# Another order of loads and work at the beginning of a gated cross-attention block

**Profiler page.** One profiled execution on the slowest core, in us unless ns is written; L12 is line 12 of the kernel. 1 busy time (PEld: TensorE's weight loads), 2 busy tenths in 40 slices (PEclk: granted clock), 3 DMA queues, 4 the chain that ended last, 5 costly groups with the idle time before them and its releaser, 6 DMA issues.

```text
span 772.7 us, 10296 instructions
## 1 busy us (share of the span) xinstructions
PE 738.2 (96%) x3490; PEld 334.7 (43%) x3490; DVE 515.0 (67%) x774; ACT 408.4 (53%) x768; POOL 218.6 (28%) x327
## 2 busy tenths in 40 slices
PE   8869999999999999999999999999999999999995
PEld 5522343243233233233423332333544756468884
DVE  5769848956978878887797789771566222533765
ACT  4447868777767776875775867666211122222000
POOL 5332233214305414313321420010104631400444
PEclk9979999999999999999999999999999999999998
DMA  8782234316214513512331232005102565000011
GB/s 262 226 228 80 60 107 127 83 32 202 69 42 150 151 42 112 159 45 78 110 99 44 97 110 68 17 2 166 53 0 97 186 192 179 9 1 0 30 40 42
DMA packets 51891, 73.31 MB, mean 95 GB/s; under 512 B 7808, under 2 KB 42880, under 8 KB 51840
## 3 DMA queue, kind: packets, MB, share of 16 engines
q1 hardware_dynamic: 47248, 63.80, 28.3%
q0 software_dynamic: 2816, 8.46, 2.9%
q10 hardware_dynamic: 1776, 0.40, 0.3%
HBM read 45.04 MB, written 27.33 MB: 94 GB/s over the span
## 4 chain that ended last, share of the span: by engine, by line
PE 75%; DVE 13%; ACT 5%; issue 3%; DMA 2%; POOL 0%; SPq 0%; POOLq 0%; DVEq 0%; ACTq 0%
PE ps L1514 35%; PE ps L1667 12%; PE ps L1697 12%; PE ps L1639 10%; DVE negm L1161 7%; ACT hS L912 3%; PE ps L1509 2%; DVE bst L1039 2%; PE ps L1573 1%; PE ps L1653 1%; DMA w<-mTs 1%; DMA rows<-in_L_xattn_wq_dram 1%; PE ps L1568 1%; DMA w<-scrq 1%; DVE rows L1046 0%
## 5 line engine op out<-in xcount | busy, mean ns | idle before, releaser
L1161 DVE TENSOR_REDUCE negm<-ps 128x2 f32<-128x1024 f32 x256 | 303.6, 1221 | 72.3 <-PE ps L1639 64.9
L912 ACT ACTIVATE hS<-ps 128x512 f32<-128x512 f32 x512 | 280.7, 604 | 119.4 <-PE ps L1697 117.5
L1697 PE MATMUL ps<-w 98*128 98x512 bf16 x512 | 171.1, 386 | 10.7 <-DMA w<-mTs 5.8
L1639 PE MATMUL ps<-w 96*128 96x512 bf16 x512 | 154.5, 383 | 6.4 <-DVE negm L1161 4.5
L1667 PE MATMUL ps<-hS,mix 128*17 128x512 f32 x1024 | 134.7, 598 | 0.2
L1697 PEld LDWEIGHTS ps<-w 98*128 98x128 bf16 x512 | 44.0, 97 | 163.4 <-ACT hS L912 77.1
L1639 PEld LDWEIGHTS ps<-w 96*128 96x128 bf16 x512 | 47.6, 99 | 59.6 <-DVE negm L1161 11.9
L1361 DVE SCALAR_TENSOR_TENSOR ctxs<-qk,ps 128x512 f32<-128x512 f32 x32 | 22.0, 688 | 71.1 <-ACT qk L948 46.7
L948 ACT ACTIVATE qk<-ps 128x512 f32<-128x512 f32 x32 | 19.1, 597 | 75.8 <-PE ps L1514 72.4
L1514 PE MATMUL ps<-w,hS 128*128 x256 | 55.6, 379 | 0.0
L1514 PEld LDWEIGHTS ps<-w,hS 128*128 128x128 f32 x256 | 48.6, 190 | 7.0 <-issue 0.5
(11 more groups left out here) (215 smaller groups left out, 848.1 us busy)
## 6 DMA issues: line engine op xcount, KB each, us to landing
w<-scrq SPq DMA_DIRECT2D x32, 384.0 KB, 4.2
scrk<-mix SPq DMA_DIRECT2D x24, 256.0 KB, 2.2
scrq<-mix SPq DMA_DIRECT2D x16, 384.0 KB, 3.4
scrq<-mix SPq DMA_DIRECT2D x24, 256.0 KB, 2.5
w<-scrk SPq DMA_DIRECT2D x32, 192.0 KB, 2.9
w<-scrk SPq DMA_DIRECT2D x32, 128.0 KB, 3.0
w<-in_L_ffn_W_experts_dram SPq DMA_DIRECT2D x8, 512.0 KB, 8.1
mix<-scrf SPq DMA_DIRECT2D x4, 528.0 KB, 3.9
```

Of the source, the lines that this page charges most:

```text
L912: nc.scalar.activation(prob[:, kt % PROB_SLOTS, s % HG, :], slot_bank(("unit", u)), ACT.Exp, scale=SC).then_inc(s_exp, 1)
L1161: V.tensor_reduce(negm[:, gi % 2, h, 2 * t2:2 * t2 + 2], ps[:, bank:bank + 2, :], AX.X, ALU.max, negate=True).then_inc(s_re, 1)
L1639: last = MM(ps[:, bank + t, :], qs[0:STK, g, h, tt * P:(tt + 1) * P], ks[0:STK, g, h, :], start=True, stop=True)
L1697: MM(take(("unit", u)), ks[:, g, h, kt * P:(kt + 1) * P], qs[:, g, h, :], start=True, stop=True).then_inc(s_sT, 1)
```

**Starting point.**

| | before |
|---|---|
| time, median of 3 runs | 774.14 us (774.02 to 775.43) |
| profiled execution | 774.76 us, span 772.7 us |
| mean granted TensorE clock | 0.991 |
| TensorE busy | 738.2 us (96%) |
| VectorE busy | 515.0 us (67%) |
| ScalarE busy | 408.4 us (53%) |
| chain that ended last | TensorE 75%, VectorE 13%, ScalarE 5%, issue 3%, DMA 2% |

**Computes.**

```python
def attention(query, key, value):                      # L0_xattn_ref
    q = (query @ wq.T + bq).reshape(B, L, H, Dh).transpose(0, 2, 1, 3)
    k = (key @ wk.T + bk).reshape(B, L, H, Dh).transpose(0, 2, 1, 3)
    v = (value @ wv.T + bv).reshape(B, L, H, Dh).transpose(0, 2, 1, 3)
    attn = softmax(einsum('bhld,bhsd->bhls', q, k) / Dh ** 0.5)
    return einsum('bhls,bhsd->bhld', attn, v).transpose(0, 2, 1, 3).reshape(B, L, E)

x = x + tanh(g_xattn[0]) * attention(layernorm(x), ctx_1024, ctx_1024)
x = x + tanh(g_ffn[0]) * ffn(layernorm(x))             # self attention, shared net, routed experts
```

**Modification.** Instance 0 gets a branch of its own in SyncE's order: the keys' parts are stored, then the queries' first part, then the keys of group 0 are loaded, then the other query parts are stored and the queries of group 0 are loaded. Group 1 is loaded once group 0 is there. Groups 2 and 3 are loaded after the rows of maxima of group 0 and of group 1 have landed, and the next context and rows, and the next instance's stores, come behind that. The first value tile of instance 1 moves from `begin()` to between the pairs of maxima, VectorE's additions for it and its statistics of instance 1 come later, and TensorE runs 12 products without use before the first pair and 10 before the first unit.

```diff
-FILL = 24
+FILL, FILL_STACK, FILL_ROWS = 24, 12, 10
...
-    BEGIN = [[2, 3, 6, 7, 0, 1, 4, 5, 8, 9], [2, 3, 6, 7, 8, 0, 1, 4, 5, 9]]
+    BEGIN = [[2, 3, 6, 7, 0, 1, 4, 5, 8, 9], [2, 3, 6, 7, 0, 1, 4, 5, 8, 9]]
...
+                def queries(g):
+                    sp.dma_start(qs[0:STK, g], heads(scrq, NTERM, g)).then_inc(s_stk[g], 16)
...
-                if n < 2:
+                if n == 0:
+
+                    for part in range(NPART):
+                        put(1, part, ready[part])
+                    put(0, 0, ready[0])
+                    sp.wait_ge(s_scr[1], SCR[1])
+                    keys(0)
+                    put(0, 1, ready[1])
+                    put(0, 2, ready[2])
+                    sp.wait_ge(s_scr[0], SCR[0])
+                    queries(0)
+
+                    sp.wait_ge(s_stk[0], 64)
+                    keys(1)
+                    queries(1)
+
+                    for g in range(2, NG):
+                        sp.wait_ge(s_mrow, 16 * (g - 1))
+                        keys(g)
+                        queries(g)
+                    return
+                if n == 1:
...
             next_ctx(2)
             load_x(2)
             load_x(3)
-
-            sp.wait_ge(s_mrow, 16)
             stack(1)
...
             def begin_second():
-                for t in BEGIN[1][:4] + BEGIN[1][5:9]:
+                for t in BEGIN[1][:8]:
...
             begin_rest(0, 1)
             later_parts(1)
-            stats(1)
             begin_rest(0, 0)
             later_parts(0)
+            stats(1)
             dve.wait_ge(s_bv, 16)
             cross_values(0, 0)
             cross_values(0, 1)
-            cross_values(1, 0)
             for q in range(LEAD):
                 row_max(q)
-                if q == LEAD - 3:
+                if q == LEAD - 4:
+                    cross_values(1, 0)
+                if q == LEAD - 2:
                     cross_values(1, 1)
...
+            def fill(o, count):
+
+                for _ in range(count):
+                    MM(o[:, 0:2 * P], identb[:], identb[:].unsqueeze(1).to_broadcast([P, 2, P]), start=True, stop=True)
...
-                for t in BEGIN[1][:5]:
+                for t in BEGIN[1][:4]:
                     cross_tile(1, t)
...
                 if t == 0:
                     take(key)
+                    emptied(("proj", 1, 3))
...
-            second += [(second_value, 1, t) for t in range(2)]
-            between = {2: 2, 4: 1, 5: 1, 6: 1, 8: 1, 9: 1, 10: 1}
+            second += [(second_value, h, t) for h in range(2) for t in range(2)]
+            between = {2: 2, 3: 1, 4: 1, 5: 1, 6: 1, 8: 2, 9: 1, 10: 1}
+
+            fill(ps[:, 5, :], FILL_STACK)
...
+                        o = take(("unit", u))
+                        if u == 0:
+
+                            fill(o, FILL_ROWS)
                         if s == 0:
                             pe.wait_ge(s_mrow, (gi + 1) * 16)
-                        MM(take(("unit", u)), ks[:, g, h, kt * P:(kt + 1) * P], qs[:, g, h, :],
+                        MM(o, ks[:, g, h, kt * P:(kt + 1) * P], qs[:, g, h, :],
                            start=True, stop=True).then_inc(s_sT, 1)
```

More of the change, by code:

```diff
@@ L533, in put, with keys, heads @@
                         sp.dma_start(d_, p_[:, o, :].unsqueeze(1).to_broadcast([P, c, L])).then_inc(s_scr[0], 16)
-                ready = (s_p0, s_p1, s_spl)
-                if n < 2:
+                def keys(g):
+                    row = 0
+                    for terms in range(NPART, 0, -1):
+                        sp.dma_start(ks[row:row + terms * DH, g], heads(scrk, terms, g)).then_inc(s_stk[g], 16)
+                        row += terms * DH
+                def heads(scr, terms, g):
+                    return scr[par, 0:terms].rearrange("r (d h) t -> (r d) h t", h=NH)[:, g * HG:(g + 1) * HG]
+                def queries(g):
+                    sp.dma_start(qs[0:STK, g], heads(scrq, NTERM, g)).then_inc(s_stk[g], 16)
+                ready = (s_p0, s_p1, s_spl)
+                if n == 0:
[17 more added lines that the diff above has]
+                if n == 1:
                     for X in (1, 0):
@@ L543, in stack @@
                         put(1, part, ready[part])
[L545 to L552, removed]
                 for g in range(NG):
@@ L561, in stack @@
                         sp.wait_ge(s_scr[0], (n + 1) * SCR[0])
-                    sp.dma_start(qs[0:STK, g], heads(scrq, NTERM, g)).then_inc(s_stk[g], 16)
-                    if n == 0 and g == 0:
-                        sp.wait_ge(s_stk[0], 64)
+                    queries(g)
             late = [
```

**Outcome.** The edit hardly moved the run time (-0.23%).

| | before | after |
|---|---|---|
| time, median of 22 runs each | 774.26 us (773.45 to 777.89) | 772.45 us (771.11 to 776.54) |
| ratio to the kernel before | | 0.9977, 95% interval 0.9967 to 0.9987 |
| profiled execution | 774.76 us, span 772.7 us | 771.94 us, span 769.8 us |
| mean granted TensorE clock | 0.991 | 0.996 |

The kernel became 0.23% faster, about 1.8 us, where 5.5 us were forecast. Four views of the profile after follow. In its code L1665 is the product of the maxima's pairs (L1639 before), L1729 the score unit (L1697), L1672 the turn of the maxima (L1646), L1600 the idle product and L1180 the reduction (L1161).

What follows compares the result with a forecast made beforehand. The prediction took the long loop of score units, paced by TensorE, VectorE and ScalarE together, to set the end; 4.6 + 1.5 + 0.7 - 0.3 - 1.0 = 5.5 us saved gave 768.6 us, between 765.6 and 772.2 us.

Steps and rivals of the forecast that it cites:

- The first rows' copy: Before the first unit: the 8 KB copy of the maxima's rows takes about 2.3 us instead of 6.89; 4.6 us saved.
- The clock: From 40 to 60 us: a shorter wait, filled by idle products, removes most of the low clock; 1.5 us saved.
- The queries' first load: At the beginning: with the keys ahead it is a bit faster and VectorE ready 1.4 us earlier; 0.7 us saved.
- The two value products between the maxima: Between the maxima: they cost TensorE 1.7 us, mostly in the shadow of VectorE; 0.3 us lost.
- The late traffic: Near 55 us: moved loads meet the third group's rows, and the next instance's stack is ready near 75 us; 1.0 us lost.
- the other half of the worry: Next instance's stack: late traffic stalls it and the third group's rows 4 us each, giving 775.5 us; slower had 0.03.

**Why the prediction was wrong in size.**

The forecast was 768.6 us, 5.5 us faster; the kernel took 772.45 us, 1.8 us faster. The main cause: the new order of the loads alone gives 4.3 us, and two other parts of the change, both priced wrongly, take 2.5 us of it back. These two are the keys' loads put ahead of the last stores of the queries, and the value tile moved between the pairs of maxima. The ratios to the kernel before show it: 0.9945 with the loads' order alone in the kernel before, 0.9977 for the whole change, 0.9945 for the change with the early loads of group 0's keys undone, and 0.9927 with the moved value tile undone as well.

In what follows the first pair is the first product for the maxima, the turn is TensorE's turn of the first group's maxima, the first unit is the first score product, which needs their rows, and the fourth copy is ScalarE's issue of the fourth group's rows, some 35 us behind it.

- **The first rows' copy: forecast 4.6 us saved; right.** It was to take 2.3 us instead of 6.89 once the big loads no longer ran ahead of it. It took 2.1 us, and the stretch from the turn to the first unit fell from 7.76 to 2.88 us, 4.9 us saved. The Trainium skill, in "DMA: Bandwidth & Descriptors", section "Anatomy of one DMA", which treats copies issued through GpSimd, puts the fixed cost of a transfer at about 2.0 us, with most of it in confirming the last byte. The copy here goes through ScalarE's queue; its 2.1 us for 8 KB, with the DMA engines' share at 0.02 from 42 to 46 us, are near that figure.
- **The clock: forecast 1.5 us saved; the low clock went as forecast, for somewhat less, and it hangs on a wait that the forecast didn't look at.** Before, TensorE had stood idle for 5.8 us, and the granted clock was 0.74 and 0.75 in the stretches from 40 to 60 us and 0.50, the lower of its two levels (1.2 GHz), from 46 to 54 us. From the first unit to the fourth copy the kernel before took 35.98 us, the one with the loads' order alone 35.23 us, with a new wait of 1.4 us in it, and the changed kernel with early keys and moved tile undone, which has no such wait, 34.75 us. So the clock was worth up to 1.2 us there. But with the idle products left out of the changed kernel the clock fell at another place: behind a wait of 3.13 us for the first stack it was 0.83 in the stretch from 30 to 40 us, eight turns of rows took 1.91 us instead of 1.04, and the gain of the whole change was gone (ratio 0.9997). The forecast priced the idle products at the second wait, the one for the first rows, where a kernel without them kept a clock of 1.00 over a wait of 0.9 us. The traces put their 1.5 us at the first wait, which the moved value products had emptied. The Trainium skill, "TensorE: Matmul & The Clock Gate", Part 1, says that "the default state is throttled, and activity releases the throttle"; the rows agree, with 0.50 behind the idle stretch and 1.00 again from 56 us, after TensorE had been at work since 48.45 us.
- **The queries' first load: forecast 0.7 us saved; wrong, and the largest error.** Loading the keys ahead of the last two parts of the queries was taken as work moved out of the way. The queries' load did get shorter (3.47 us against 3.86). But its start is set by the last store's landing, and this came later: SyncE issues in order, waits until 21.15 us for the keys' stores to land, then issues three loads, and only at 22.56 us the second part of the queries. The last store was issued at 23.54 us although VectorE had its data at 22.32 us, 1.5 us sooner than before. In four traces with early keys the stores had landed at 26.97 to 28.59 us, in four without at 25.87 to 26.24 us, and the first pair was 1.1 us later in the mean instead of 0.7 us sooner. Undoing the early keys gave 2.5 us by the ratios, and 2.9 us where the value tile had been put back too; the fourth copies of the two pairs of traces are 1.4 and 1.9 us apart, so a part of the 2.5 us stays open. How much of the late landing is SyncE's late issue and how much a slower store is open too: with the early keys undone the last store still took 3.41 us to land.
- **The two value products between the maxima: forecast 0.3 us lost; it is 0.9 to 1.7 us.** They were taken to run in VectorE's shadow, that is, while TensorE would wait for VectorE anyway. But VectorE's eight reductions are the chain there, and the products moved two things on it: a query product came one pair earlier and held up one reduction, and two value products stood ahead of the turn. The turn came 1.18 us later behind the first pair, nearly the same in two pairs of traces that differ in this part (11.64 against 10.46, 11.63 against 10.46 us). VectorE's additions for the tile, 0.66 us between two reductions, are the likely cause of another 0.5 us behind the first unit (35.30 against 34.75 us). The times give 0.9 and 1.4 us, with intervals that overlap.
- **The late traffic: forecast 1.0 us lost; about right, and not in every run.** The next context, rows and stores now run from 58.28 us, and in the changed kernel's trace the third group's rows took 5.62 us and TensorE waited 1.6 us. The stretch up to the fourth copy was 36.00 us with this wait and 35.28 or 35.30 us in two traces without it, 0.7 us. It was there in three of the seven traces with the moved loads. The next instance's stack, the other half of the worry, did not wait. With the two 512 KB loads moved into an idle gap of the DMA engines the kernel was no faster (ratio 0.9987), so this is a side cost.

With the measured 2.5 us lost in place of 0.7 us saved, and 0.9 us lost in place of 0.3 us, the forecast's sum of 5.5 us would have come to 1.7 us; 1.8 us were measured. That the two agree so closely is in part luck, as each of these terms is known to about 1 us.

What the traces and times leave open: in the changed kernel's trace the fourth copy is 3.2 us earlier than before, the median only 1.8 us faster. The profiled run, 771.94 us, is one of the better of 22 (771.11 to 776.54). The kernel with the later rows' loads in the gap has the same beginning, and its trace had the first pair at 32.11 us behind a wait of 2.91 us, followed by the low clock in spite of the idle products and a first unit at 47.80 us instead of 45.23. Such beginnings would explain the spread; that they make up the slower of the 22 runs is only argued.

**What to carry to other kernels.**

A small copy that all engines wait for should find the DMA engines empty: holding back loads that nobody needs yet turned 6.89 us into 2.1 us and gave 4.3 us in the end. Where one engine issues in order, as SyncE here, an issue put ahead of the critical one costs its own time and its waits, even where the data moved is the same: undoing one such reordering gave 2.5 us. And work moved into a "shadow" must be checked against the chain that casts it: behind VectorE's last operation before the turn there was no shadow for the value products.

**What the runs showed of the hardware that was not expected.**

- The low clock cost less than half speed suggests. At 0.50 two units and a pair of maxima took 1.71 us of TensorE, at 1.00, in the trace with the loads' order alone, the same step took 1.13 us, near VectorE's 1.22 us for the one reduction in it; and TensorE stood idle until 48.45 us in any case. So 0.74 and 0.75 granted over 20 us cost the loop up to 1.2 us.
- Issuing the last store 1.18 us sooner than the kernel before (22.70 us, with the early keys undone, against 23.88 us) bought 0.12 us of landing: it took 3.41 us, where the kernel before took 2.35 us. The DMA engines' share was 0.94 from 22 to 28 us with the sooner store and 0.81 before, but 0.90 in the trace with the loads' order alone, where the store took 2.37 us. Whether that traffic is the reason was not isolated.
- Waits that differ by a microsecond had different outcomes for the clock: in the stretch from 30 to 40 us it stayed at 1.00 after a wait of 1.97 us and was 0.83 after 2.91 and 3.13 us.
